# An embedding-and-interaction tower: which engine copies one looked-up half, and the order of the last round's products

### What does this kernel compute?

```python
# 2048 samples, 26 id fields, one table of 128-wide rows per field, one dense vector of 128
e = jnp.stack([tbl_f[ids[:, f]] for f in range(26)], axis=1)
combined = jnp.concatenate([e, r_dense_x[:, None, :]], axis=1)           # 27 vectors
z = jnp.einsum('bfd,bgd->bfg', combined, combined)[:, triu_i, triu_j]    # 351 pairs
h = jnp.concatenate([z, r_dense_x], axis=1)                              # 479
h = jnp.maximum(h @ W_top1 + b_top1, 0.0)                                # 512
h = jnp.maximum(h @ W_top2 + b_top2, 0.0)                                # 256
y = h @ W_top3
```

### Which lines change?

VectorE now copies the second tile's half of the next chunk's lookup 0, right after its last one-hots and as soon as the last gram is made; ScalarE still copies the second tile's half of lookup 1. Since two engines now free `tr_ps`, its semaphores become two, one for each buffer. In the last round the second tile's four grams stand one behind the other: grams 1 and 2 go to the two banks of the `tr_ps` buffer that the last rows have left, grams 0 and 3 to `gram_ps`. The dense products of layer1 blocks 0 and 1, then layer 2 of the chunk before, then the dense products of blocks 2 and 3 follow the grams.

```diff
-        tr_ready = sem("tr_ready")
-        tr_evac = sem("tr_evac")
+        tr_ready = [sem(f"tr_ready{b}") for b in range(2)]
+        tr_evac = [sem(f"tr_evac{b}") for b in range(2)]
...
-            return steps + of(1, "second tile looked up", [0]) + layer3s + of(1, "second tile looked up", [1])
+            return steps + of(1, "second tile copied", [0]) + layer3s + of(1, "second tile looked up", [1])
...
         LAST = START + [step for step in ROWS if step not in layer2s] + of(0, "dense parts")
-        for r in range(GR):
-            LAST += grams_of(1, r) + of(0, "layer1 step", [N_P], [r])
-        LAST += (layer2s + late + own(pairs[:2] + pairs_his[:2] + pairs_los[:2]) + of(-1, "late layer3")
+        LAST += of(0, "gram", [1], range(GR)) + of(0, "layer1 step", [N_P], range(2)) + layer2s
+        LAST += (of(0, "layer1 step", [N_P], range(2, M1)) + late + own(pairs[:2] + pairs_his[:2] + pairs_los[:2]) + of(-1, "late layer3")
...
+        def gram_apart(i, s, r):
+            return i == CHUNKS - 1 and s == 1 and 0 < r < GR - 1
+        def gram_bank(i, s, r):
+            return tr_ps[TR_USE["rows", 1, len(UNITS[1]) - 1] % 2][:, r - 1] if gram_apart(i, s, r) else gram_ps
...
             def gram_products(i, s, r):
...
-                pe.wait_ge(gram_evac, GRS * i + n + 1)
-                out = gram_ps[:, 0:GRAM_Q * FIELDS].rearrange("p (k f) -> p k f", k=GRAM_Q)
+                if not gram_apart(i, s, r):
+                    apart_ago = i == CHUNKS - 1 and s == 1 and r == GR - 1
+                    pe.wait_ge(gram_evac, GRS * i + n + 1 - (2 if apart_ago else 0))
+                out = gram_bank(i, s, r)[:, 0:GRAM_Q * FIELDS].rearrange("p (k f) -> p k f", k=GRAM_Q)
...
             def drain_layer1(i, c, m):
                 if m == 0 and c == N_P:
                     pe.wait_ge(dense_ready, i + 2)
-                    pe.wait_ge(tr_evac, TRS * (i + 1) + 2)
+                    for evac, count in zip(tr_evac, tr_evacs(i, TRS - 1)):
+                        pe.wait_ge(evac, count)
+                elif m == 2 and c == N_P:
+                    pe.wait_ge(gram_evac, GRS * (i + 1))
...
+            def evac_second_tile(i, p):
+                n = TR_USE["looked up", p]
+                dve.wait_ge(tr_ready[n % 2], tr_use(i, n))
+                dve.wait_ge(gram_ready, GRS * i)
+                at = len(GATHERED) + 2 * p
+                nc.vector.tensor_copy(vecs[:, P:NCOL, at:at + 2],
+                                      tr_ps[n % 2][:, :, P:NCOL].rearrange("p t n -> p n t")).then_inc(tr_evac[n % 2], 1)
```

More of the change, by code:

```diff
@@ L294, in dlrm_tower, with tr_use, tr_evacs @@
                      w2[2 * c * P:(2 * c + 2) * P, :].rearrange("(c p) h -> p c h", c=2)) for c in range(2)]
-        def transposed(s, u, chunks):
-            return TRS * (chunks - 1) + TR_USE["rows", s, u] + 1
+        def tr_use(i, n):
+            return TRS // 2 * i + n // 2 + 1
+        def tr_evacs(i, n):
+            return [TRS // 2 * i + (n + 2 - b) // 2 + 1 for b in range(2)]
+        def gram_apart(i, s, r):
+            return i == CHUNKS - 1 and s == 1 and 0 < r < GR - 1
+        def gram_bank(i, s, r):
+            return tr_ps[TR_USE["rows", 1, len(UNITS[1]) - 1] % 2][:, r - 1] if gram_apart(i, s, r) else gram_ps
         HALVES = [(0, 6), (6, NL)]
@@ L399, in gather_tile @@
                     if not first:
-                        pool.wait_ge(tr_ready, transposed(s, u, i))
+                        n = TR_USE["rows", s, u]
+                        pool.wait_ge(tr_ready[n % 2], tr_use(i - 1, n))
                         pool.sem_inc(pool_gate)
@@ L420, in look_up @@
                 if h == 0:
-                    pe.wait_ge(tr_evac, TRS * i + n + 1)
+                    pe.wait_ge(tr_evac[n % 2], tr_use(i, n))
                 if h == 0 and first:
@@ L431, in look_up @@
                                                 start=first_k and part is table_hi, stop=last_k and part is table_lo)
-                    last.then_inc(onehot_used if d < DS - 1 else tr_ready, 1)
+                    last.then_inc(onehot_used if d < DS - 1 else tr_ready[n % 2], 1)
             def transpose_rows(i, s, u):
@@ L440, in transpose_rows @@
                     last = nc.tensor.transpose(out[:, k, :], rows[s][:, f, :], ident[:])
-                last.then_inc(tr_ready, 1)
+                last.then_inc(tr_ready[n % 2], 1)
             def gram_products(i, s, r):
@@ L446, in gram_products @@
                     vectors_at = TR_USE["looked up", LP - 1] if s == 0 else TR_USE["rows", 1, len(UNITS[1]) - 1]
-                    pe.wait_ge(tr_evac, TRS * i + vectors_at + 3)
+                    for evac, count in zip(tr_evac, tr_evacs(i, vectors_at)):
+                        pe.wait_ge(evac, count)
                 n = s * GR + r
-                pe.wait_ge(gram_evac, GRS * i + n + 1)
-                out = gram_ps[:, 0:GRAM_Q * FIELDS].rearrange("p (k f) -> p k f", k=GRAM_Q)
+                if not gram_apart(i, s, r):
+                    apart_ago = i == CHUNKS - 1 and s == 1 and r == GR - 1
+                    pe.wait_ge(gram_evac, GRS * i + n + 1 - (2 if apart_ago else 0))
+                out = gram_bank(i, s, r)[:, 0:GRAM_Q * FIELDS].rearrange("p (k f) -> p k f", k=GRAM_Q)
                 for k, j in product(range(GRAM_Q), range(PER_MM)):
@@ L601, in make_onehots @@
                     if used % DS == DS - 1:
-                        dve.wait_ge(tr_ready, TRS * used_i + TR_USE["looked up", used // DS] + 1)
+                        n = TR_USE["looked up", used // DS]
+                        dve.wait_ge(tr_ready[n % 2], tr_use(used_i, n))
                     else:
@@ L640, in split_layer1 @@
                                                ALU.max, ALU.subtract).then_inc(tower_evac[n % 2], 1)
-            stages = {"split": split_table, "weights lo": split_weights, "samples": samples,
+            stages = {"split": split_table, "weights lo": split_weights, "second tile copied": evac_second_tile, "samples": samples,
                       "dense parts": split_dense, "pairs lo": split_pairs, "layer1": split_layer1,
@@ L695, in evac_lookup @@
                 n = TR_USE["looked up", p]
-                act.wait_ge(tr_ready, TRS * i + n + 1)
+                act.wait_ge(tr_ready[n % 2], tr_use(i, n))
                 at = len(GATHERED) + 2 * p
-                copy(vecs[:, :, at:at + 2], tr_ps[n % 2][:, :, 0:NCOL].rearrange("p t n -> p n t")).then_inc(tr_evac, 1)
+                copy(vecs[:, :, at:at + 2], tr_ps[n % 2][:, :, 0:NCOL].rearrange("p t n -> p n t")).then_inc(tr_evac[n % 2], 1)
             def evac_tile_lookup(i, p, s):
                 n = TR_USE["looked up", p]
-                act.wait_ge(tr_ready, TRS * i + n + 1)
+                act.wait_ge(tr_ready[n % 2], tr_use(i, n))
                 if s == TILES_PER_CHUNK - 1:
@@ L708, in evac_tile_lookup @@
                 if s == TILES_PER_CHUNK - 1:
-                    done.then_inc(tr_evac, 1)
+                    done.then_inc(tr_evac[n % 2], 1)
             def evac_rows(i, s, u):
                 n, unit = TR_USE["rows", s, u], UNITS[s][u]
-                act.wait_ge(tr_ready, TRS * i + n + 1)
+                act.wait_ge(tr_ready[n % 2], tr_use(i, n))
                 src = tr_ps[n % 2][:].rearrange("p b (k n) -> p (b k) n", n=P)
                 copy(vecs[:, s * P:(s + 1) * P, unit[0]:unit[-1] + 1],
-                     src[:, 0:len(unit), :].rearrange("p f n -> p n f")).then_inc(tr_evac, 1)
+                     src[:, 0:len(unit), :].rearrange("p f n -> p n f")).then_inc(tr_evac[n % 2], 1)
             def dense_vector(i):
@@ L728, in evac_gram @@
                 copy(gram[:, :, s, r * GRAM_Q:(r + 1) * GRAM_Q].rearrange("p f k -> p k f"),
-                     gram_ps[:, 0:GRAM_Q * FIELDS].rearrange("p (k f) -> p k f", k=GRAM_Q)).then_inc(gram_evac, 1)
+                     gram_bank(i, s, r)[:, 0:GRAM_Q * FIELDS].rearrange("p (k f) -> p k f", k=GRAM_Q)).then_inc(gram_evac, 1)
             def split_dense(i):
@@ L777, in take_round @@
                             stages[stage](i + chunk, *at)
-            for _ in range(2):
-                act.sem_inc(tr_evac)
+            for b in range(2):
+                act.sem_inc(tr_evac[b])
             act.sem_inc(gram_evac)
```

### Where does the old version spend its time?

The page is one execution under the profiler, slowest core; times in us unless marked ns, Lnnn a source line. Parts: engine busy times, 40 slices in busy tenths (PEclk is TensorE's granted clock), DMA queues, the critical chain, the costliest instruction groups (busy, mean ns, idle before and its releaser), DMA issues.

```text
span 361.0 us, 14250 instructions
## 1 busy us (share of the span) xinstructions
PE 330.9 (92%) x6320; PEld 312.2 (86%) x6320; DVE 277.4 (77%) x676; ACT 152.4 (42%) x271; POOL 247.0 (68%) x263
## 2 busy tenths in 40 slices
PE   0786888799999999999999999999999999999787
PEld 0776878799999999998989999998989999999686
DVE  4999999993998569981999659983898749941451
ACT  3374633424444352533434352443434343444532
POOL 5777777777777777777777777777777777772000
PEclk9998999999999999999999999999999999999999
DMA  6969322332224222332225222242225222220000
GB/s 221 331 209 287 94 60 59 83 95 57 60 56 141 53 56 61 97 96 58 54 61 140 55 54 57 72 130 56 53 60 131 65 57 56 58 66 25 4 3 3
DMA packets 17117, 30.97 MB, mean 86 GB/s; under 512 B 7488, under 2 KB 9152, under 8 KB 17056
## 3 DMA queue, kind: packets, MB, share of 16 engines
q0 software_dynamic: 8192, 16.79, 17.8%
q1 hardware_dynamic: 8864, 13.27, 12.0%
HBM read 30.03 MB, written 0.01 MB: 83 GB/s over the span
## 4 chain that ended last, share of the span: by engine, by line
PE 80%; DVE 7%; POOL 5%; issue 3%; DMA 2%; ACT 2%; DVEq 0%; POOLq 0%
PE tr_ps L429 36%; PE gram_ps L454 14%; PE tower_ps L476 7%; PE tr_ps L440 7%; PE tower_ps L477 6%; PE tower_ps L478 6%; POOL rows L403 5%; DVE onehot L605 4%; DVE work L622 3%; DMA rows<-in_tbl,idx 2%; PE tower_ps L472 1%; ACT work L680 1%; ACT vecs L680 1%; PE tr_ps L476 1%; PE tower_ps L548 1%
## 5 line engine op out<-in xcount | busy, mean ns | idle before, releaser
L403 POOL DMA_INDIRECT rows<-in_tbl,idx x256 | 246.2, 962 | 79.5 <-issue 77.1
L605 DVE TENSOR_TENSOR onehot<-ids_bc,row_no 128x1024 fp32r<-128x1024 int16 x145 | 167.3, 1212 | 6.0 <-DMA ids_bc<-in_lookup_ids 5.8
L429 PE MATMUL tr_ps<-onehot,table_hi 128*128 128x256 f32 x580 | 147.2, 293 | 12.8 <-DVE table_lo L574 11.2
L429 PE MATMUL tr_ps<-onehot,table_lo 128*128 128x256 f32 x580 | 141.8, 283 | 0.0
L429 PEld LDWEIGHTS tr_ps<-onehot,table_hi 128*128 128x128 f32 x580 | 111.5, 192 | 14.5 <-issue 11.1
L429 PEld LDWEIGHTS tr_ps<-onehot,table_lo 128*128 128x128 f32 x580 | 112.0, 193 | 0.0
L680 ACT ACTIVATE vecs<-tr_ps 128x512 f32<-128x512 f32 (+2 forms) x94 | 72.1, 774 | 93.0 <-PE tr_ps L429 80.3
L680 ACT ACTIVATE work<-gram_ps 128x208 f32<-128x208 f32 x64 | 34.8, 543 | 67.0 <-PE gram_ps L454 65.2
L622 DVE STREAM_TRANSPOSE work<-work 128x32 f32<-128x32 f32 x416 | 52.4, 192 | 12.8 <-ACT work L680 12.6
L454 PEld LDWEIGHTS gram_ps<-vecs 128*26 128x26 f32 x4096 | 45.3, 103 | 18.3 <-ACT work L680 3.3
L454 PE MATMUL gram_ps<-vecs 128*26 128x26 f32 x4096 | 56.8, 191 | 4.7 <-ACT work L680 2.0
(11 more groups left out here) (63 smaller groups left out, 309.2 us busy)
## 6 DMA issues: line engine op xcount, KB each, us to landing
work<-in_lookup_tbl SPq DMA_DIRECT2D x8, 512.0 KB, 5.8
rows<-in_tbl,idx POOLq DMA_INDIRECT x256
ids_bc<-in_lookup_ids SPq DMA_DIRECT2D x7, 384.0 KB
ids_bc<-in_lookup_ids SPq DMA_DIRECT2D x9, 256.0 KB
raw_w<-in_lookup_tbl SPq DMA_DIRECT2D x2, 512.0 KB, 6.7
dense_next<-in_x_cols SPq DMA_DIRECT2D x8, 128.0 KB
raw_w<-in_w_rows SPq DMA_DIRECT2D x3, 256.0 KB, 6.5
raw_w<-in_W_top SPq DMA_DIRECT2D x2, 256.0 KB, 2.9
```

What stands on the lines that cost most here:

```text
L403: pool.indirect_dma_start(out=rows[s][:, f, :], out_offset=None, in_=tables[IN_SLOT[f]][:, :], in_offset=bass.IndirectOffsetOnAxis(ap=idx[ ...
L429: last = nc.tensor.matmul(tr_ps[n % 2][:, t, 0:NCOL], part[:, 2 * p + t, d * KD + k, :], place(LP * DS * i + step)[:, k, t, :], start=firs ...
L605: nc.vector.tensor_tensor(place(count).rearrange("p k t n -> p k (t n)"), ids_bc[:, 2 * p:2 * p + 2, :].rearrange("p t n -> p (t n)").unsq ...
```

### How fast was the old version?

| what | value |
|---|---|
| median of 3 runs | 365.68 us (363.06 to 367.79) |
| profiled execution | 363.24 us, span 361.0 us |
| TensorE | busy 330.9 us (92%) |
| VectorE | busy 277.4 us (77%) |
| ScalarE | busy 152.4 us (42%) |
| GpSimd | busy 247.0 us (68%) |
| granted TensorE clock, mean | 0.995 |
| the chain that ended last | PE 80%, DVE 7%, POOL 5%, issue 3%, DMA 2%, ACT 2% |

### What happened to the run time?

Faster: a run takes 0.67% less time than it did.

The changed kernel takes 362.19 us (median of 20 executions, 360.24 to 368.9); the kernel before, beside it, takes 364.35 us (20 executions, 362.94 to 367.79). The ratio is 0.9933 with a 95% interval of 0.9909 to 0.9956, so the change gains 0.7%: 2.4 us by the ratio, 2.2 us by the two medians. The 368.9 us are of one execution in a slower state, which the ratio leaves out.

A forecast was written before the change was run, and what follows sets the result against it. TensorE, 92% busy, was taken to bound the kernel nearly everywhere. The terms -1.0 + 0.4 - 2.6 sum to -3.2 us, rounded to a forecast of 362.2 us, expected range 359.8 to 364.4 us.

The forecast's parts named there:

- The term for the middle rounds: End of five middle rounds: VectorE's copy ends earlier than ScalarE's, TensorE starts 0.2 us sooner each, 1.0 us gained.
- The last round's term: Last round, first gram of second tile to pairs' transposes: without waits 7.2 us of work, end 2.6 us sooner.
- The first round's term: First round: VectorE has no room, so TensorE's wait for VectorE's pairs grows by the copy's 0.4 us.
- The strongest way to the other side: First round's late copy pushes one-hots and lookups by 1.2 us, last round meets issue gap and samples wait: 366.2 us.

### Why the total was near and its terms were not

The change has two parts: VectorE instead of ScalarE copies half of the next chunk's first lookup at the end of a round, and in the last round four gram groups stand one behind the other with the other products behind them. The forecast was 362.2 us, made of 1.0 us gained in five middle rounds, 0.4 us lost in the first and 2.6 us gained in the last. The time came out as 362.19 us, but by luck: two terms missed with opposite signs, and the kernel before had been measured as 365.68 us (three executions) where twenty gave 364.35. The sum forecast 3.2 us of gain; 2.2 to 2.4 us were measured.

**The main cause of the measured gain is the middle rounds, 2.9 us shorter because the moved copy shifted them against GpSimd's gathers.** With the copy moved alone the kernel took 362.5 us, 0.57% less than before, and its five middle rounds together (the third to the seventh) 203.50 us against 206.26; with the whole change 203.31. With the last round reordered alone they took 206.27, and with only the semaphores split 206.35. The copy gains only beside GpSimd's gathers: with these left out for all chunks but the first, the five rounds took 196.77 us with ScalarE's copy and 199.26 with VectorE's.

**The term for the middle rounds was three times too small.** The forecast counted a shorter wait, 0.2 us a round: TensorE waited 0.35 us for ScalarE, and VectorE would be 0.2 earlier. That mechanism is there: the waits came down by 0.9 us over five rounds, from 1.74 to 0.85 us (forecast 1.0). Missing was that gram groups of 64 products take 0.73 us or up to 0.98, according to where they fall against GpSimd's gathers, which start every 1.25 us: products stop entering TensorE for about 0.2 us around a gather's start and again from 0.40 us behind it. The shorter rounds shifted the groups against the gathers, and nine of forty instead of five of forty took 0.73 us, others held up less; that is 2.0 us by the traces. With the gathers left out, all groups take 0.73 us and a round 39.35 us with ScalarE's copy. That the gathers cause it is shown by that run; that the shift is what the copy brought follows from the traces of three kernels with VectorE's copy (203.3 to 203.5 us for five rounds) and three with ScalarE's (206.3 to 206.4), and from the copy's gain turning into a loss without the gathers. A shift of the rounds made by other means was not tried. The wait that the copy was moved for was itself a result of the gathers: without them TensorE does not wait for ScalarE at all at a middle round's end, and with VectorE's copy the kernel is 2.7 us slower than with ScalarE's.

**The last round's term failed.** The step was that in the stretch from the second tile's first gram to the transposes of the pairs (9.86 us before) work of 7.2 us is left once the waits between the grams are gone, "0.7 less if the issue gap returns". The work was sized rightly; the gap was not, and the clock had no term. The gap lies behind the 220th product from the first gram and got 2.15 us long, as TensorE reached it 1.9 instead of 4.3 us after that gram's start; behind it the granted clock was 0.50 for some 3 us, and about fifteen products took 0.21 us each instead of 0.12. The windows of the changed kernel's TensorE (window, us, busy with the number of products, clock, DMA share, GB/s):

```profile
343.00:344.00 1.00, 0.33 (x36) 0.98 0.00 0
344.00:345.00 1.00, 1.00 (x20) 0.50 0.00 0
...
346.00:347.00 1.00, 1.00 (x6) 0.50 0.00 0
347.00:348.00 1.00, 1.00 (x9) 0.82 0.00 0
```

The sum of 7.2, 2.15 and 15 times 0.09 us is 10.7, and 10.61 us were measured (9.86 before). Reordered alone, the last round made the kernel 0.25% slower, with an interval from none to 0.5%. With half of layer 2 put between the second and third gram the gap was 0.64 us, the clock stayed at 1.00 and the same stretch took 8.35 us, near the 7.9 us that the forecast had for a gap of 0.7 us. The clock's fall came with both long gaps (1.87 and 2.15 us) and with none of the five of 0.39 to 1.01 us at the same product; but in the kernel without gathers and with VectorE's copy it fell there too, behind idle times of 0.84 and 0.80 us. So that the gap made it fall is argued, not shown.

The gap's end goes with the supply of instructions: in all seven traces that have it TensorE goes on 1.2 to 1.45 us after a packet of the instruction queue landed, while that landing itself lies between 2.5 and 4.1 us behind the first gram. In the eighth, where TensorE at half clock came to the place 1.5 us after the landing, there is no gap. That TensorE waits for those very instructions is read from these distances; no run changed the supply. The Trainium skill, page "Runtime: NRT & Kernel Launch", section "Instruction fetch mechanics", says that the sequencer refills its instruction memory in blocks of 16 KiB (256 instructions) over its own DMA queue, and that the crossing is mostly hidden. The page of the profile agrees on the size (the instruction queue moved 0.82 MB in 50 packets, 16.4 KB each); on the cost the measurement decides: 0.39 to 2.15 us at this place. In the trace of the kernel before it is the only gap of over 0.3 us that names nothing but issue.

**The first round's term can't be judged well.** The forecast had VectorE's 0.4 us reach TensorE through the pairs. With the copy alone TensorE waited 1.1 us longer for it at the first round's end (2.17 against 1.03 us), the wait of 2.1 us for gathered rows behind it was gone, the wait for the pairs ended 0.45 us later (74.85 against 74.40 us), and the third round started 0.27 us later (105.83 against 105.56 us). That fits. But the traces differ more than that in their first 65 us for other reasons: with the semaphores split and ScalarE's copy that start was at 108.83 us, with the first gathered rows 1.4 us later (a wait of 4.5 us instead of 3.1) and a lower granted clock around 52 us. In the changed kernel's own trace the wait for the pairs was 1.9 us instead of 0.33, but it was 1.65 us with the last round reordered alone and ScalarE's copy, so it is not the copy's. That trace had the lower clock three times in its first 100 us, the one before once.

**The strongest way to the other side** was named as the first round delaying everything by 1.2 us while the last round fails. The last round did fail, by the gap and the clock and with no wait for the samples, yet the middle rounds paid for it; of the 1.1 us at the first round's end 0.3 us was left by the third round's start.

Open is what part of the full change's last round is a loss. The parts measured alone give -0.57% and +0.25%, the whole gives -0.67%; the intervals (each 0.23 to 0.35% to either side) allow both a small loss and none. Open is also what in a gather holds TensorE up, GpSimd's instruction or the DMA traffic it starts: the experiment left out both. In the hole shown, in the group that the kernel before runs at 123.26 us, the DMA share was at most 0.02. Two things speak for a hold-up in the supply of instructions to TensorE, without showing it: no hole comes among the first 40 products of a group, as if the first ones were in stock, and among lookup products 0.12 us apart none is to be seen.

### What carries over to other kernels?

Before a short wait is removed from a tuned loop, lay the engines that run at a rhythm of their own beside it: if the same group of short instructions takes two durations, look for what starts at a fixed distance from the holes in the longer ones, since a shift of 0.3 us can then bring or cost several times itself. Do not put bursts of short TensorE instructions one behind the other without looking at gaps that name nothing but issue; longer products between them, that have to be done anyway, shortened such a gap here from 2.15 to 0.64 us. And compare stretches between fixed marks, not the totals of two profiled executions, when start-up and clock differ from one to the next.

### What did the hardware show that was not expected?

- Beside GpSimd's gathers TensorE's stream of short products (10 ns apart) stops for about 0.2 us at two moments: from 0.09 us ahead of a gather's recorded start to 0.11 to 0.15 us behind it, and from 0.40 to 0.60 us behind it. Of a group's products the first 40 are never held up. In products that are 0.12 us apart no such hole is to be seen: of 765 neighbouring pairs of lookup products in the five rounds 35 are over 0.15 us apart, with the gathers and without. Eight groups in a round, seven of them hit, and the wait that hangs on the last of them made 1.9 us of a round of 41.25.
- The rounds' lengths fit the gathers' rhythm of 1.25 us: 41.25 us before is 33 of them, and two rounds after (190.82 less 109.61 us, 81.2) are 65. Whether the loop locks onto them was not tried.
- An issue gap of TensorE (0.39 to 2.15 us) came behind the same product of the last round in seven of eight traces, and ended 1.2 to 1.45 us after a packet of the instruction queue had landed. In the eighth TensorE came there later than that.
- A gap of 1.87 or 2.15 us in TensorE's work, soon after one of 0.80 us, was followed within 2 us of its end by a granted clock of 0.50; gaps of 0.39 to 1.01 us at the same place were not. In one trace the clock fell 1.0 us behind an idle time of 0.80 us, itself 0.6 us behind one of 0.84; the other traces have the same two and kept the clock there.
- VectorE's copy of 128x256 float32 from PSUM into the strided vectors took 0.45 to 0.46 us, ScalarE's of the same shape about 0.50.
